# Every second group of key tiles in fp32 for P times V, and the key sums on VectorE alone

## The edit

In a group of odd number (here called wide) P times V is one fp32 matmul for each tile and head instead of three bf16 ones. V tiles of wide groups are evicted and stored as fp32, those of the others as high and low part, each tile in the same 512 bytes of a partition; VectorE makes no low part of P or V for them. GpSimd makes no key sums any more: VectorE adds every group off the diagonal (but the first, written by ScalarE) to wsum, and makes tot of wsum's two halves in one add. The division of O by the sums moves from GpSimd to VectorE.

```diff
@@ -38,19 +38,16 @@
         self.slots = [(u, b) for u, (R, g, p) in enumerate(self.units) for b in range(g + 1)]
         self.slot0 = {u: s for s, (u, b) in reversed(list(enumerate(self.slots)))}
-        self.sums, self.psums, n, m = [], [], 0, 0
+        self.sums, n = [], 0
         for u, i in self.groups:
             g = self.units[u][1]
             if i >= 4 * g:
                 n += 1 if g == 0 and i == 0 else 2
-            elif self.pooled(u, i):
-                m += 1 if i == 1 else 2
             elif i > 0:
                 n += 1
             if g > 0 and i == 4 * g - 1:
-                n += 2
+                n += 1
             self.sums.append(n)
-            self.psums.append(m)
         self.kv_next = self.q_next = 0
...
@@ -61,9 +58,12 @@
         self.n_banks = self.banks
 
-    def pooled(self, u, i):
-
-        return i % 2 == 1 and i < 4 * self.units[u][1] - 1
+    def wide(self, i):
+
+        return i % 2 == 1
+
+    def wide_tile(self, key):
+        return key[0] == "v" and self.wide(key[4] // 2)
 
...
@@ -432,7 +434,7 @@
         self.xs = scr("xs_scr", [12, 128, 8, 2, 512])
         self.ks = scr("ks_scr", [8, 4, 128, 2, 1024])
-        self.vs = scr("vs_scr", [8, 4, 128, 2, 8, 128])
+        self.vs = scr("vs_scr", [8, 4, 128, 8, 128], F32)
         self.qs = scr("qs_scr", [8, 4, 128, 2, 512])
...
@@ -473,6 +475,8 @@
                    for i, k in enumerate("qkv")}
         self.ost = [cut(A, 80 + 2 * i, 2).rearrange("p (h t) -> p h t", h=2) for i in range(OST)]
+        self.ov = [cut(A, 80 + 2 * i, 2).rearrange("p (a h d) -> p a h d", a=4, h=2) for i in range(OST)]
+        self.o32 = [cut(A, 80 + 2 * i, 2).bitcast(F32) for i in range(OST)]
         self.sq = cut(A, 88, 4).rearrange("p (i t) -> p i t", i=4)
...
@@ -488,7 +492,8 @@
         self.q2 = cut(A, 28, 4).rearrange("p (a h t) -> p a h t", a=2, h=2)
         self.kt = [cut(Bb, 8 * i, 4).rearrange("p (h t) -> p h t", h=2) for i in range(KV_SLOTS)]
-        self.vt = [cut(Bb, 8 * i + 4, 4).rearrange("p (h t d) -> p h t d", h=2, t=8) for i in range(KV_SLOTS)]
+        self.vt = [cut(Bb, 8 * i + 4, 4).rearrange("p (t h d) -> p t h d", h=2, t=8) for i in range(KV_SLOTS)]
+        self.v32 = [cut(Bb, 8 * i + 4, 4).bitcast(F32).rearrange("p (t d) -> p t d", t=8) for i in range(KV_SLOTS)]
         self.qt = [cut(Bb, 48 + 2 * i, 2).rearrange("p (h t) -> p h t", h=2) for i in range(Q_SLOTS)]
...
@@ -717,8 +725,8 @@
         else:
             t = 4 * (n - 1) + i
-            e.dma_start(out=self.vs[4 * R:4 * R + 4, j, :, :, t, :].rearrange("a p h d -> p h a d"),
-                        in_=o.rearrange("p h (a d) -> p h a d", a=4)).then_inc(sem, 16)
+            e.dma_start(out=self.vs[4 * R:4 * R + 4, j, :, t].rearrange("a p d -> p a d"),
+                        in_=self.o32[k % OST].rearrange("p (a d) -> p a d", a=4)).then_inc(sem, 16)
 
...
@@ -862,14 +874,23 @@
         u, i = w.groups[G]
         g = w.units[u][1]
-        e.wait_ge(s["v_pl"], self.pl_no[G])
+        if w.wide(i):
+            e.wait_ge(s["a_exp"], 2 * G + 2)
+        else:
+            e.wait_ge(s["v_pl"], self.pl_no[G])
         if i == 0 and u >= 1:
             e.wait_ge(s["a_oc"], u)
         for par in range(2):
             cc = 2 * i + par
             slot = w.slot0[u] + cc // 8
             q0 = 64 * max(0, cc - 8 * g)
-            vt = self.vt[slot % KV_SLOTS][:, :, cc % 8]
+            if w.wide(i):
+                vt, p = self.v32[slot % KV_SLOTS][:, cc % 8], self.p32[G % 2][:, par]
+                for h in range(2):
+                    last = e.matmul(self.O[0][64 * h:64 * h + 64, q0:512], vt[:, 64 * h:64 * h + 64],
+                                    p[:, h, q0:512], start=(cc == 0), stop=(cc == 8 * g + 7))
+                continue
+            vt = self.vt[slot % KV_SLOTS][:, cc % 8]
             ph, pl = self.ph[G % 2][:, par], self.pl[G % 2][:, par]
...
@@ -954,7 +975,7 @@
             elif kind == "n4":
                 p = w.units[k][2]
-                e.wait_ge(s["g_div"], k + 1)
+                e.wait_ge(s["v_t32"], k + 1)
                 if k >= 2:
...
@@ -1019,8 +1040,11 @@
             e.wait_ge(s["c_st"][k % OST], 16 * (k // OST))
         hi = self.ost[k % OST][:, 0]
+        if w.wide_tile(key):
+            e.activation(out=self.o32[k % OST], in_=bank, func=AF.Copy, bias=0.0, scale=1.0).then_inc(s["a_ev"], 1)
+            return
         if kind == "v":
-            e.activation(out=hi, in_=bank, func=AF.Copy, bias=0.0, scale=1.0).then_inc(s["a_ev"], 1)
+            e.activation(out=self.ov[k % OST][:, :, 0], in_=bank.rearrange("p (a d) -> p a d", a=4), func=AF.Copy, bias=0.0, scale=1.0).then_inc(s["a_ev"], 1)
             return
...
@@ -1036,10 +1060,9 @@
             e.wait_ge(s["v_bank"], self.gno["bd", R, g])
         if G >= 2:
-            e.wait_ge(s["v_pl"], self.pl_no[G - 2])
-            if w.pooled(*w.groups[G - 2]):
-                e.wait_ge(s["g_sum"], w.psums[G - 2])
-            elif w.sums[G - 2]:
+            if self.pl_no[G - 2]:
+                e.wait_ge(s["v_pl"], self.pl_no[G - 2])
+            if w.sums[G - 2]:
                 e.wait_ge(s["v_sum"], w.sums[G - 2])
...
@@ -1093,8 +1116,11 @@
                 e.wait_ge(s["t_bank"], self.tno[k])
                 if k > 0:
-                    e.wait_ge(s["g_div"], k)
+                    e.wait_ge(s["v_t32"], k)
                 e.reciprocal(self.s32, self.fbank(k)).then_inc(s["v_bank"], 1)
+                e.wait_ge(s["a_oc"], k + 1)
+                e.wait_ge(s["v_bank"], self.gno[k])
+                e.tensor_tensor(self.t32, self.t32, self.s32, ALU.mult).then_inc(s["v_t32"], 1)
             elif kind == "p":
...
@@ -1163,7 +1189,9 @@
         o = self.ost[w.proj_no[(key,)] % OST]
         if kind == "v":
-            e.tensor_tensor(o[:, 1], bank, o[:, 0], ALU.subtract).then_inc(s["v_bank"], 1)
+            ov = self.ov[w.proj_no[(key,)] % OST]
+            e.tensor_tensor(ov[:, :, 1], bank.rearrange("p (a d) -> p a d", a=4), ov[:, :, 0],
+                            ALU.subtract).then_inc(s["v_bank"], 1)
         else:
...
@@ -1199,21 +1229,23 @@
         tot = self.tot[u % 2]
         if i < 4 * g:
-            if i > 0 and not w.pooled(u, i):
-                if i == 2:
+            if i > 0:
+                e.wait_ge(s["a_exp"], 2 * G + 2)
+                if i == 1:
                     e.wait_ge(s["a_w"], self.aw_no[u])
                 ws = self.wsum.rearrange("p s h q -> p (s h q)")
                 self.add(e, ws, ws, self.p32f[b])
             if i == 4 * g - 1:
-                e.wait_ge(s["g_sum"], w.psums[G])
-                self.add(e, tot, tot, self.wsum[:, 0])
-                self.add(e, tot, tot, self.wsum[:, 1])
+                if u >= 2:
+                    e.wait_ge(s["t_bank"], self.tno[u - 2])
+                self.add(e, tot, self.wsum[:, 0], self.wsum[:, 1])
             return
         for par in range(2):
             q0 = 64 * (2 * i + par - 8 * g)
+            if g == 0 and i == 0 and par == 0:
+                continue
+            e.wait_ge(s["a_exp"], 2 * G + par + 1)
             if g == 0 and i == 0:
-                if par == 0:
-                    continue
                 e.wait_ge(s["a_w"], self.aw_no[u])
...
@@ -1299,12 +1331,6 @@
                     e.wait_ge(s["c_bias"], 16)
                 e.tensor_tensor(self.xo, self.xo, self.rowb, ALU.add).then_inc(s["g_xo"], 1)
-            elif kind == "s" and w.pooled(*w.groups[k]):
-                self.pool_s(e, k)
-            elif kind == "n3":
-                e.wait_ge(s["v_bank"], self.gno[k])
-                e.wait_ge(s["a_oc"], k + 1)
-                e.tensor_tensor(self.t32, self.t32, self.s32, ALU.mult).then_inc(s["g_div"], 1)
             elif kind == "ln":
...
@@ -1315,21 +1341,6 @@
                 self.pool_rstd(e, n - 1, "v_lny", "g_lny")
         self.pool_rstd(e, 15, "v_lny", "g_lny")
-
-    def pool_s(self, e, G):
-
-        w, s = self.w, self.s
-        u, i = w.groups[G]
-        tot, p = self.tot[u % 2], self.p32[G % 2]
-        e.wait_ge(s["a_exp"], 2 * G + 2)
-        if i == 1:
-            if u >= 2:
-                e.wait_ge(s["t_bank"], self.tno[u - 2])
-            e.tensor_tensor(tot, p[:, 0], p[:, 1], ALU.add).then_inc(s["g_sum"], 1)
-            return
-        for par in range(2):
-            e.wait_ge(s["g_sum"], w.psums[G] - 2 + par)
-            e.tensor_tensor(tot, tot, p[:, par], ALU.add).then_inc(s["g_sum"], 1)
 
```

More of the change, by code:

```diff
@@ L73, in put @@
         self.items.append(item)
-        if item[0] in ("lo", "bmx", "bd2", "n3", "res", "tl"):
+        if item[0] in ("lo", "bmx", "bd2", "n3", "res", "tl") or item[0] == "ev" and self.wide_tile(item[1]):
             self.closed.add(self.bank[item[1:]])
@@ L117, in run @@
         self.put(*item)
-        if k == "ev":
+        if k == "ev" and self.wide_tile(item[1]):
+            self.after(1, "st", *item[1:])
+        elif k == "ev":
             self.after(1, "lo", *item[1:])
```

(17 more changed lines are left out.)

## What the kernel has to compute

```python
# attention: data (4, 4096, 1024), 16 heads of 64, causal
qkv = einsum('btc,oc->bto', data, qkv_w) + qkv_b
q, k, v = heads(split(qkv, 3))
att = einsum('bhqd,bhkd->bhqk', q, k) * scale
att = softmax(where(causal, att, -inf))
out = einsum('bhqk,bhkd->bhqd', att, v)
attn = einsum('btc,oc->bto', out, out_w) + out_b
# low-rank feed-forward: rank 256, width 4096
P = einsum('bsd,dr->bsr', x, U1)
H = gelu(einsum('bsr,rf->bsf', P, V1) + b1)
ffn = einsum('bsr,rd->bsd', einsum('bsf,fr->bsr', H, U2), V2) + b2
# the layer, everything in fp32
x = layernorm(x + attn(x))
x = layernorm(x + ffn(x))
```

## Where the time went without the edit

| what | value |
|---|---|
| time before, median of 3 runs | 2749.51 us (2740.11 to 2828.05) |
| the profiled execution, its time | 2742.57 us |
| its span (core 1, the slowest) | 2741.0 us; all cores 2719.2 to 2741.0 |
| TensorE (PE) busy | 2372.4 us, 87% |
| VectorE (DVE) busy | 1905.6 us, 70% |
| ScalarE (ACT) busy | 1045.3 us, 38% |
| GpSimd (POOL) busy | 646.3 us, 24% |
| mean granted clock, core 1 | 0.948 |

### One profiled run, no edit

How to read it: one execution, slowest core, us unless ns; L and a number is a source line. 1 busy time by engine, 2 the same in 40 slices (tenths; PEclk the granted TensorE clock), 3 DMA queues, 4 the chain that set the end, 5 groups by cost and what they waited for, 6 DMA issues and landing times.

```text
span 2741.0 us, 41148 instructions; the slowest of 8 cores (2719.2 to 2741.0 us)
## 1 busy us (share of the span) xinstructions
PE 2372.4 (87%) x15080; PEld 1011.6 (37%) x15080; DVE 1905.6 (70%) x1629; ACT 1045.3 (38%) x1294; POOL 646.3 (24%) x260
## 2 busy tenths in 40 slices
PE   4899999989888888899999998678787878999996
PEld 1344443333333333344443333223333333434432
DVE  3336598798979898765786998699899853243343
ACT  2334445454544444332543444344343222222221
POOL 0000101133324443200100433253464311010111
PEclk9899999999999999999999999899899889999998
DMA  7664553453342130333533322333131153010111
GB/s 202 195 223 127 192 181 115 155 161 110 102 131 100 63 112 28 108 119 98 177 106 111 118 74 78 108 119 101 62 89 51 43 158 96 1 62 16 47 62 47
DMA packets 214756, 291.15 MB, mean 106 GB/s; under 512 B 108448, under 2 KB 154656, under 8 KB 211488
## 3 DMA queue, kind: packets, MB, share of 16 engines
q1 hardware_dynamic: 214560, 288.52, 33.1%
HBM read 196.21 MB, written 92.27 MB: 105 GB/s over the span
## 4 chain that ended last, share of the span: by engine, by line
PE 47%; DVE 21%; issue 14%; DMA 7%; ACT 6%; POOL 4%; SPq 1%; DVEq 0%; ACTq 0%; POOLq 0%
DVE arB L1186 7%; PE O L876 7%; PE F L738 6%; PE S L852 6%; PE F L739 5%; PE F L740 5%; DVE wsum L1176 4%; PE O L738 4%; PE O L740 3%; PE O L739 3%; ACT arB L1063 3%; PE S L738 3%; PE S L740 3%; PE S L739 3%; DVE tot L1176 2%
## 5 line engine op out<-in xcount | busy, mean ns | idle before, releaser
L1063 ACT ACTIVATE arB<-S,mneg 128x1024 f32<-128x1024 f32 (+6 forms) x640 | 587.7, 967 | 744.4 <-PE S L852 330.9
L1186 DVE TENSOR_TENSOR arB<-arB 128x2048 bf16<-128x2048 f32 x192 | 568.5, 2970 | 119.9 <-ACT arB L1063 119.6
L876 PE MATMUL O<-arB 128*64 128x512 bf16 (+7 forms) x3840 | 439.1, 364 | 134.9 <-DVE arB L1186 97.1
L738 PE MATMUL F<-arA 128*128 128x512 bf16 x1080 | 422.9, 392 | 83.5 <-DVE arA L1090 34.5
L852 PE MATMUL S<-arB 64*128 64x512 bf16 (+7 forms) x3840 | 425.5, 353 | 34.8 <-ACT arB L1063 24.4
L739 PE MATMUL F<-arA 128*128 128x512 bf16 x1080 | 420.4, 389 | 0.0
L740 PE MATMUL F<-arA 128*128 128x512 bf16 x1080 | 419.8, 389 | 0.0
L1332 POOL TENSOR_TENSOR tot<-tot,arB 128x1024 f32<-128x1024 f32 x96 | 357.6, 3725 | 163.0 <-ACT arB L1063 156.1
L876 PEld LDWEIGHTS O<-arB 128*64 128x64 bf16 x3840 | 198.5, 111 | 375.9 <-issue 286.3
L1307 POOL TENSOR_TENSOR t<-t,s 128x512 f32<-128x512 f32 x32 | 74.1, 2315 | 882.3 <-DVE s L1097 882.3
L852 PEld LDWEIGHTS S<-arB 64*128 64x128 bf16 x3840 | 153.1, 97 | 286.8 <-issue 186.1
(11 more groups left out here) (111 smaller groups left out, 2468.8 us busy)
## 6 DMA issues: line engine op xcount, KB each, us to landing
arB<-ks_scr SPq DMA_DIRECT2D x80, 512.0 KB, 4.8
arB<-vs_scr SPq DMA_DIRECT2D x80, 512.0 KB, 6.0
xs_scr<-arA SPq DMA_DIRECT2D x12, 2048.0 KB, 13.2
arA<-xs_scr SPq DMA_DIRECT2D x12, 2048.0 KB, 8.2
stg<-x_fullT SPq DMA_DIRECT2D x32, 512.0 KB, 5.4
ks_scr<-arA SPq DMA_DIRECT2D x64, 256.0 KB, 2.8
vs_scr<-arA SPq DMA_DIRECT2D x64, 256.0 KB, 3.2
stg<-qkv_wT SPq DMA_DIRECT2D x24, 512.0 KB, 5.7
```

Source lines behind the costliest of these rows:

```text
L738: e.matmul(out, lh, rh, start=start, stop=False)
L876: last = e.matmul(self.O[0][64 * h:64 * h + 64, q0:512], vt[:, a, 64 * h:64 * h + 64], b[:, h, q0:512], start=(cc == 0 and a == 0 and b is ...
L1063: e.activation(out=self.p32[G % 2][:, par, :, q0:512], in_=self.S[par][:, :, q0:512], func=AF.Exp, bias=self.mneg[:, u:u + 1], scale=0.125 ...
L1186: e.tensor_tensor(self.plf[b], self.p32f[b], self.phf[b], ALU.subtract).then_inc(s["v_pl"], 1)
```

## A guess before measuring

The prediction took TensorE to bound the early attention stages, VectorE and the waits behind it the later ones. Returned idle time and waits, -140 us, against +55 us for fp32 gave 2,665 us; range 2,605 to 2,870 us.

## Measured

New time over old: 0.9599, so faster.

The changed kernel took 2646.7 us (median of 4 runs, 2635.05 to 2989.8) against 2759.85 us before (4 runs, 2740.11 to 2828.05). Either kernel is some per cent slower in some of its executions, when the cores of one die show a lower granted clock, and every ratio here leaves such runs out (2989.8 and 2828.05 above). The ratio to the kernel before is 0.9599 with a 95% interval of 0.9504 to 0.9694: about 110 us faster. The median span of the eight cores in the profiled executions fell from 2735 to 2612 us, by 123 us.

The account below looks back on a forecast made before the run.

Parts of the forecast that it names:

- Where the gain lies: Attention stages: vector work counts in the later ones, about 1,200 us, where TensorE idles for roughly 200 us.
- VectorE's load: VectorE over the whole kernel: its load drops by some 220 us, with the diagonal groups nearer 290 us.
- The length of its instructions: VectorE's remaining wide instructions: with GpSimd silent they fall towards 2.28 us each, 100 us more saved.
- That the two parts add up: VectorE: 285 us of saved subtractions, less 165 us of added sums, plus 100 us from GpSimd's silence, taken together.
- ScalarE's 74 us of waits for GpSimd's sums: ScalarE: its 74 us of waits for GpSimd's sums go, counted among the gains.
- The price of fp32 on TensorE: P times V in wide groups: fp32 matmuls cost TensorE 0.45 us more a group, 55 us in all.
- the doubt on the heads: TensorE's fp32 matmuls in a wide group: 1.3 us if the two heads still pair, 2.6 us if not; middle taken.
- The rival forecast: TensorE's fp32 matmuls: dearer than transposes, heads not overlapping, 4 us a group, time near 2,870 us; chance about one in three.
- Returned idle time: Later attention stages: about half of TensorE's idle time and the waits come back, 140 us less.

## Afterwards

### Why the prediction was right in its time, and where its steps missed

The main cause: in its long stages the kernel before made TensorE wait for VectorE's queue of subtractions (the low part of P) and key sums, whose instructions were stretched by GpSimd's adds. The change takes every second subtraction out of that queue and silences GpSimd, and TensorE pays about 50 us for its fp32 matmuls. TensorE's waits for the subtractions fell from 127 to 28 us. With the fp32 matmuls replaced by three bf16 ones each, the changed kernel came to 0.9419 of before, a relief of 160 us; the fp32 price brings it back to 0.9599, 110 us faster. The chain of work that ended last, by engine, in the kernel before and, second, after:

```profile
PE 47%; DVE 21%; issue 14%; DMA 7%; ACT 6%; POOL 4%; SPq 1%; DVEq 0%; ACTq 0%; POOLq 0%
```

```profile
PE 75%; DMA 8%; DVE 6%; issue 5%; ACT 3%; POOL 2%; SPq 1%; DVEq 0%; ACTq 0%; POOLq 0%
```

**Where the gain lies: right.** The prediction put it in the later stages, where VectorE was busy 93% and TensorE 85% of a stretch. Of the eight attention stages, which take from 141 to 389 us, the long ones, the third, fourth, seventh and eighth, lost 26, 44, 21 and 39 us, 130 us in all (medians of the cores). The fifth and sixth, later but short, lost nothing.

**VectorE's load: right, a little undersized.** Forecast was a fall of 220 to 290 us; it fell from 1905.6 to 1572.0 us, 334 us. The length of its instructions fell as forecast: 2.97 to 2.33 us for a wide subtraction (one of a full group, 128x2048), 2.66 to 2.29 us for a sum of the same size.

**That the two parts add up: wrong.** The prediction summed what the saved subtractions and GpSimd's silence give to VectorE. Each alone gives most of the gain: with all products in bf16 and GpSimd silent the kernel took 0.9674 of before; with the fp32 products, and GpSimd's sums and division put back, 0.9601, the same as the full change's 0.9599. By the median span of the eight cores the first gave 93 us, the second 114 us and both together 123 us. So once fp32 had taken 96 wide subtractions out of VectorE's queue, silencing GpSimd (and giving VectorE 72 adds more) was worth some 10 us at most.

**ScalarE's 74 us of waits for GpSimd's sums, counted as a gain: wrong.** A third buffer for P in the kernel before took these waits away and left the time at 1.0015 (0.9987 to 1.0042). What GpSimd cost was the length of VectorE's instructions: 120 GpSimd adds on a constant, whose results nobody waits for, made the kernel with all products in bf16 144 us slower (0.9674 to 1.0199), with TensorE idle 194.9 instead of 85.0 us before P times V; they made the changed kernel about 50 us slower. The smaller loss fits fp32 products working as slack, as TensorE needs nothing of VectorE for a group in fp32 (its idle time before these was 0.0 us); no run separates this from VectorE's shorter queue. The Trainium skill ("SBUF — State Buffer", Who interferes with whom) says that a VectorE instruction with two SBUF inputs contends with a GpSimd instruction that reads SBUF, under an exclusive lock. The trace agrees: a subtraction that takes 2.28 us with GpSimd silent takes up to 4.46 us beside GpSimd's adds.

**The price of fp32 on TensorE: right in size, by luck.** The forecast was 0.45 us a group and 55 us in all, the middle between 1.3 us (as fast as fp32 transposes, the two heads side by side) and 2.6 us (heads one after the other), less 1.53 us for the bf16 group; that middle is 0.42 us more, or 52 us. The group takes 1.87 us to the next batch against 1.46 us, 0.41 us more; times 124 (96 full groups, and the diagonal ones counted by their columns) that is 51 us, and about 50 us were measured. But the reasons do not hold: the heads do run side by side, for which the prediction had 1.3 us, less than the bf16 group. What it had too low was the matmul itself, and the doubt on the heads made up for it. A matmul of 512 columns shows as two records of 0.62 us, and the four matmuls' eight records end within 1.94 us; bf16 matmuls of 0.38 us, not paired, start every 0.21 us, so each overlaps the next by 0.17 us, and with no more overlap than that eight fp32 records would take about 3.7 us (an estimate). The rival forecast, heads one after another at 4 us a group and 2,870 us, did not come. By the Trainium skill ("FP8 and Floating Point Precision", TensorE Precision Notes) true fp32 makes four passes, where the bf16 parts make three, an estimate of a third more; 1.87 over 1.46 is 1.28, so the trace nearly agrees.

**Returned idle time: near in size, but not by its terms.** 140 us was forecast, as about half of TensorE's 200 us of idle time and of the waits, a share for which no reason was given; 160 us was measured, and the interval of that ratio leaves some 145 to 175 us. Between the kernel before and the changed one with three bf16 matmuls in place of each fp32 one, TensorE's idle time fell by 124 us (368.6 to 244.4) and its busy time for as many matmuls by 45 us (2372.4 to 2327.6). The second part is not in the prediction: a wait of TensorE can cost more than its length, since the clock may fall in it. In the kernel before, around 916 us:

```profile
911.95 6.63 DVE L1186 TENSOR_TENSOR arB<-arB 128x2048 bf16<-128x2048 f32 x2
...
916.52 2.77 PE L876 MATMUL O<-arB 128*64 128x512 bf16 x12 [4.45 <-DVE arB L1186]
```

```profile
900.00:912.00 12.00, 12.00 (x80) 4.46 (x76) 12.00 (x7) 6.84 (x7) 7.32 (x4) 1.00 0.07 24
912.00:925.00 13.00, 8.55 (x45) 2.96 (x44) 11.16 (x6) 3.73 (x5) 3.84 (x2) 0.74 0.35 122
```

TensorE waited 4.45 us for a subtraction, and the twelve matmuls behind it took 2.77 us instead of 1.53 us: the granted clock was 1.00 until 912 us and 0.50, 1.2 instead of 2.4 GHz, from 916 to 922 us. The Trainium skill ("TensorE: Matmul & The Clock Gate", What's actually happening) puts it so: "the default state is throttled, and activity releases the throttle." The trace agrees. Over the whole execution the mean granted clock was 0.948 before and 0.964 with the three bf16 matmuls.

**What stays open.** With GpSimd silent and all products in bf16, VectorE's load was only 48 us lower than before, yet 90 us were gained. TensorE's idle time before P times V fell by 50 us (134.9 to 85.0) and its busy time for the same matmuls by 30 us (2372.4 to 2342.7); which part of the first is VectorE's shorter instructions and which the division and the handing over of the sums was not separated. The first stage is 11 us longer in the changed kernel, and 7 to 11 us in all kernels that store V tiles as fp32 (332 to 336 us), also where TensorE did not pay for fp32; it takes 325 us where none is. The cause was not looked for.

### What to carry to other kernels

- Two reliefs of one queue do not add up: price each against the waits that the other leaves. Here GpSimd's silence alone moved the kernel by 3.3%, the fp32 products alone by 4.0%, and both by 4.0%.
- An fp32 matmul in place of three bf16 part products cost TensorE about 28% more here (1.87 us a group against 1.46 us) and frees VectorE of the low part; it paid in the stages where TensorE waited for the subtraction.
- A wait in the list of waits is worth nothing until a run without it says so: 74 us of ScalarE's waits for GpSimd, taken away, gave 0.

### What the runs showed of the hardware

- fp32 matmuls with 64 output rows, one head in each half of the columns, overlap as bf16 ones do: eight records of 0.62 us (two for each matmul) end within 1.94 us.
- VectorE and GpSimd slow each other both ways: GpSimd's add of 128x1024 fp32 took 3.73 us beside a full VectorE and 2.69 us beside a lighter one, VectorE's wide subtraction 2.97 us beside GpSimd's adds and 2.28 us without them.
- In the profiled execution of the changed kernel cores 4 and 5 alone had a granted clock of 0.81 from 400 to 500 us, TensorE being busy all of that stretch (the other six had 0.97 to 1.00), and their second stage took 220 and 225 us against 196 to 204 us in the others.
